# Latent attention of sixteen heads: values stationary and probabilities moving, by blocks of four query tiles

**Trace summary.** How to read it: one execution, slowest core, us unless ns; L and a number is a source line. 1 busy time by engine, 2 the same in 40 slices (tenths; PEclk the granted TensorE clock), 3 DMA queues, 4 the chain that set the end, 5 groups by cost and what they waited for, 6 DMA issues and landing times.

```text
span 785.5 us, 16270 instructions
## 1 busy us (share of the span) xinstructions
PE 730.9 (93%) x5670; PEld 642.7 (82%) x5670; DVE 488.0 (62%) x966; ACT 373.6 (48%) x733; POOL 274.1 (35%) x294
## 2 busy tenths in 40 slices
PE   3969995999999979997899999999999999989898
PEld 3658884789999867785799999999999999989787
DVE  3575765698787624787566555555666666546663
ACT  4336552656666134257545554545454545422440
POOL 5256624344342305475222222222222222301410
PEclk9879999999999989999799999999999999999999
DMA  4024001940000000003000000000000000000001
GB/s 150 1 94 176 3 3 69 253 121 1 0 0 0 1 0 1 1 0 121 1 1 1 0 1 0 0 0 0 0 0 0 0 0 0 1 1 1 1 1 54
DMA packets 6088, 20.81 MB, mean 26 GB/s; under 512 B 864, under 2 KB 4576, under 8 KB 5344
## 3 DMA queue, kind: packets, MB, share of 16 engines
q1 hardware_dynamic: 6048, 20.25, 8.0%
HBM read 19.20 MB, written 1.05 MB: 26 GB/s over the span
## 4 chain that ended last, share of the span: by engine, by line
PE 83%; DVE 8%; ACT 4%; issue 3%; POOL 1%; DMA 1%; SPq 0%; DVEq 0%; ACTq 0%; POOLq 0%
PE PS L863 15%; PE PS L146 10%; PE PS L147 9%; PE PS L148 9%; PE PS L852 8%; PE PS L841 5%; PE PS L836 5%; PE PS L837 5%; PE PS L588 2%; PE PS L297 2%; PE PS L762 1%; PE PS L840 1%; PE PS L202 1%; PE PS L310 1%; DVE VS L1378 1%
## 5 line engine op out<-in xcount | busy, mean ns | idle before, releaser
L936 DVE TENSOR_REDUCE NM<-PS 128x128 f32 (+10 forms) x128 | 96.9, 758 | 89.3 <-PE PS L841 87.8
L863 PE MATMUL PS<-KV,PT 128*128 128x64 f32 x1152 | 142.8, 269 | 0.3 <-DVE QT L943 0.3
L863 PEld LDWEIGHTS PS<-KV,PT 128*128 128x128 f32 x1152 | 138.7, 192 | 0.5 <-DVE QT L943 0.5
L923 ACT ACTIVATE PB<-PS,NM 128x1024 f32<-128x1024 f32 (+1 forms) x64 | 61.1, 955 | 103.9 <-DVE NM L936 103.9
L911 POOL TENSOR_TENSOR QL<-QT,QH 128x1024 fp32r<-128x1024 f32 x15 | 35.4, 2362 | 158.2 <-ACT QH L901 158.2
L836 PE MATMUL PS<-KH,QH 128*128 128x384 f32 (+1 forms) x192 | 76.3, 397 | 6.1 <-DVE KL L1459 6.1
L841 PE MATMUL PS<-KH,QL 128*128 128x384 f32 (+1 forms) x192 | 76.6, 399 | 0.0
L874 DVE COPY PT<-PS 128x512 f32<-128x512 f32 (+3 forms) x128 | 74.6, 583 | 3.1 <-PE PS L852 2.6
L837 PE MATMUL PS<-KL,QH 128*128 128x384 f32 (+1 forms) x192 | 67.3, 351 | 0.0
L561 DVE SCALAR_TENSOR_TENSOR X<-PS,CMB,X 128x256 f32<-128x256 f32 x160 | 65.3, 475 | 0.0
L923 ACT ACTIVATE PBS<-PS,NM 128x128 f32<-128x128 f32 (+1 forms) x64 | 33.7, 527 | 50.8 <-DVE NM L936 33.5
(11 more groups left out here) (270 smaller groups left out, 1799.5 us busy)
## 6 DMA issues: line engine op xcount, KB each, us to landing
WO<-in_wo SPq DMA_DIRECT2D x1, 3072.0 KB, 28.6
UP<-in_up SPq DMA_DIRECT2D x1, 2560.0 KB, 9.4
DOWN<-in_down SPq DMA_DIRECT2D x1, 2560.0 KB, 15.2
WQN<-in_wqn SPq DMA_DIRECT2D x1, 1536.0 KB, 6.1
WV<-in_wv SPq DMA_DIRECT2D x1, 1536.0 KB, 13.7
GU<-in_gu SPq DMA_DIRECT2D x1, 1536.0 KB, 6.3
X<-in_x SPq DMA_DIRECT2D x2, 512.0 KB, 4.0
WRN<-in_wqr SPq DMA_DIRECT2D x1, 1024.0 KB, 30.3
```

What stands on the lines that cost most here:

```text
L863: last = nc.tensor.matmul(PS[:, O_BANK, 0:KVR], PT[:, n % 4, tile(sb % 4)], KV[:, sb, :], start=(sb == 0), stop=(sb == tt))
L923: nc.scalar.activation(p_view(i), s_view(i), ACT.Exp, bias=NM[:, col], accum_out=LS[:, col])\
L936: nc.vector.tensor_reduce(NM[:, bass.ds(8 * h + ORDER[i], 1)], s_view(i), axis=AX.X, op=ALU.max, negate=True)\
```

**Old kernel.**

- time, median of 3 runs: 789.56 us (786.38 to 791.37)
- time of the profiled execution: 787.26 us
- span of the profiled execution: 785.5 us
- TensorE matmuls busy: 730.9 us (93%)
- VectorE busy: 488.0 us (62%)
- ScalarE busy: 373.6 us (48%)
- GpSimd busy: 274.1 us (35%)
- TensorE's share of the chain that ended last: 83%

**Task.**

```python
q_latent = x @ wq_down
kv_latent = x @ wkv_down
q = concatenate([q_latent @ wq_nope, rope(q_latent @ wq_rope)])
k = concatenate([kv_latent @ wk_nope, rope(kv_latent @ wk_rope)])
v = kv_latent @ wv_up
scores = einsum('bthd,bshd->bhts', q, k) / D ** 0.5
scores = where(causal, scores, finfo.min)
probs = softmax(scores, axis=-1)
out = einsum('bhts,bshd->bthd', probs, v).reshape(b, t, H * D)
return out @ wo
```

**Patch.** The eight query tiles of a head become two blocks of four: tiles 7 to 4, then 3 to 0. Of a block the probabilities are transposed by key tile, one group for each key tile with up to four query tiles beside each other (12 groups a head). ScalarE writes the rounded high part of a group (PTH), and VectorE the rest (PTL). The values' high and low parts lie beside each other as one weight of 128 columns (KVHL), and PTH and PTL move past it; so the output comes transposed, with the part of the low values in partitions 64 to 127. ScalarE copies that part to OLO, and VectorE adds it to the other. The reciprocals of the row sums go to DRAM and back, broadcast over partitions, since they now lie along the free axis; GpSimd multiplies by them once for two heads and splits the result for the output product, which needs no transposes any more. The mask and its identity become fp32r from bf16. The probabilities of one block have buffers for one head, not two tiles in turn. Buffers of the feed-forward stage and its loads are moved, and a few semaphores are merged.

The core of the diff, with the removed lines left out (they are printed above):

```diff
+        P1, P0 = place(8, ("P1", [P, 4, T], F32), ("P0", [P, 4, T // 2], F32))
+        PTH, PTL, RLB, KVHL = place(117, ("PTH", [P, 4, 512], F32R), ("PTL", [P, 4, 512], F32R), ("RLB", [P, T], F32),
+                                    ("KVHL", [P, NT, P], F32R))
+        (OLO,) = place(141, ("OLO", [KVR, 512], F32))
+        (QTR,) = place(45, ("QTR", [P, H1, T], F32R))
+        SUMS = nc.dram_tensor("sums", [2, P, NT], F32)
...
+        def unit_tile(i):
+            return NT - 1 - i
         def s_view(i):
+            keys = (unit_tile(i) + 1) * P
+            if i < HIGH:
+                b = 2 * (i % 2)
+                return PS[:, b:b + 2, :].rearrange("p b n -> p (b n)")[:, 0:keys]
+            return PS[:, i - HIGH, 0:keys]
...
+        def p_rows(tt):
+            return P1[:, tt - HIGH] if tt >= HIGH else P0[:, tt]
+        def group_tiles(n):
+            return (n, range(max(HIGH, n), NT)) if n < NT else (n - NT, range(n - NT, HIGH))
+        def group_cols(n):
+            return slice(group_tiles(n)[1][0] % HIGH * P, HIGH * P)
+        def pt_bank(n):
+            return PS[:, PT_BANKS + n % 3, group_cols(n)]
...
+                if isinstance(h, int) and h == 0:
+                    pe.wait_ge(sem("a_hi"), 2)
+                    pe.wait_ge(sem("a_lo"), 2)
+                else:
+                    pe.wait_ge(sem("h_hi"), 2 * h)
+                    pe.wait_ge(sem("h_lo"), 2 * h)
+            if prev := back(h, i, (3, 2, 2, 2, 2, 3, 3, 4)[i], NT):
                 pe.wait_ge(sem("a_p"), 8 * prev[0] + prev[1] + 1)
+            s, tt = s_view(i), unit_tile(i)
+            keys = (tt + 1) * P
             for n0 in range(0, keys, 512):
                 n1 = min(keys, n0 + 512)
                 o = s[:, n0:n1]
...
+                    nc.tensor.matmul(o[:, n1 - n0 - P:n1 - n0], IDR[:, :], MASKR[:, :], start=False, stop=False)
                 last = nc.tensor.matmul(o, QL[:, p, tile(tt)], KH[:, p, n0:n1], start=False, stop=True)
...
+        def a_transpose(pe, h, n):
+            if n == 0:
+                pe.wait_ge(sem("a_p"), 8 * h + HIGH)
+            if n == NT:
+                pe.wait_ge(sem("a_p"), 8 * h + NT)
+            if prev := back(h, n, 3, GROUPS):
+                pe.wait_ge(sem("a_l"), GROUPS * prev[0] + prev[1] + 1)
+            sb, tiles = group_tiles(n)
+            for tt in tiles:
+                last = nc.tensor.transpose(PS[:, PT_BANKS + n % 3, tile(tt % HIGH)], p_rows(tt)[:, tile(sb)], IDF[:, :])
+            last.then_inc(sem("a_t"), 1)
+        def a_values(pe, h, n):
+            if n == 0 and not (isinstance(h, int) and h == 0):
+                pe.wait_ge(sem("a_n"), 2 * h)
+            if n == NT:
+                pe.wait_ge(sem("a_n"), 2 * h + 1)
+            pe.wait_ge(sem("a_l"), GROUPS * h + n + 1)
+            sb, cols = group_tiles(n)[0], group_cols(n)
+            nc.tensor.matmul(PS[:, O_BANK, cols], KVHL[:, sb, :], PTH[:, n % 4, cols], start=(sb == 0), stop=False,
+                             skip_group_check=True)
+            nc.tensor.matmul(PS[:, O_BANK, cols], KVHL[:, sb, :], PTL[:, n % 4, cols], start=False,
+                             stop=(n in (NT - 1, GROUPS - 1)), skip_group_check=True).then_inc(sem("a_o"), 1)
+        def a_group_hi(act, h, n):
+            act.wait_ge(sem("a_t"), GROUPS * h + n + 1)
             if prev := back(h, n, 4, GROUPS):
+                act.wait_ge(sem("a_o"), GROUPS * prev[0] + prev[1] + 1)
+            nc.scalar.copy(PTH[:, n % 4, group_cols(n)], pt_bank(n)).then_inc(sem("a_h"), 1)
+        def a_group_lo(dve, h, n):
+            dve.wait_ge(sem("a_h"), GROUPS * h + n + 1)
+            cols = group_cols(n)
+            nc.vector.tensor_tensor(PTL[:, n % 4, cols], pt_bank(n), f(PTH[:, n % 4, cols]), ALU.subtract)\
+                .then_inc(sem("a_l"), 1)
...
+        def head_split(pool, h, p):
+            src = QT[:, bass.ds(h, 1), :].rearrange("p o t -> p (o t)")
+            r = ring_rows(p)
+            pool_wait(pool, "h_hi", 2 * h - 1)
+            nc.gpsimd.tensor_tensor(QL[:, p, :], src, f(QH[:, p, :]), ALU.subtract).then_inc(sem("h_lo"), 1)
+            pool_wait(pool, "h_lo", 2 * h - 1)
+            pool_wait(pool, "h_hi", 2 * h)
+            nc.gpsimd.tensor_tensor(KL[r, p, :], key_rows(h, p), f(KH[r, p, :]), ALU.subtract).then_inc(sem("h_lo"), 1)
+            pool_wait(pool, "h_lo", 2 * h)
+        def head_high(act, h, p, what):
+            if not (isinstance(h, int) and h == 1):
                 act.wait_ge(sem("a_s"), 8 * (h - 1))
             if what == 0:
+                nc.scalar.copy(QH[:, p, :], QT[:, bass.ds(h, 1), :].rearrange("p o t -> p (o t)")).then_inc(sem("h_hi"), 1)
             else:
...
+        def a_exp(act, h, p, i):
+            first = isinstance(h, int) and h == 0
             act.wait_ge(sem("a_m"), 8 * h + i + 1)
...
+        def a_out_low(act, h, block):
+            act.wait_ge(sem("a_o"), GROUPS * h + (NT if block else GROUPS))
+            if not (isinstance(h, int) and h == 0 and block):
+                act.wait_ge(sem("a_n"), 2 * h + 1 - block)
+            nc.scalar.copy(OLO[:], PS[KVR:P, O_BANK, :]).then_inc(sem("a_ol"), 1)
+        def a_out(dve, h, p, block):
+            dve.wait_ge(sem("a_ol"), 2 * h + 2 - block)
+            dst = QT[ring_rows(p), bass.ds(h - p, 1), 512 * block:512 * block + 512].rearrange("p o t -> p (o t)")
+            nc.vector.tensor_tensor(dst, PS[0:KVR, O_BANK, :], OLO[:], ALU.add).then_inc(sem("a_n"), 1)
+        def a_weights_sum(dve, h, p):
             dve.wait_ge(sem("a_p"), 8 * h + 8)
...
+        def sp_sums(sp, h, p, q):
+            sp.wait_ge(sem("a_rl"), h + 1)
+            if h >= 2:
+                sp.wait_ge(sem("rl_in"), 16 * (h - 1))
+            sp.dma_start(SUMS[p], RL[:, NT * p:NT * p + NT]).then_inc(sem("rl_out"), 16)
+            sp.wait_ge(sem("rl_out"), 16 * (h + 1))
+            if h >= 2:
+                sp.wait_ge(sem("a_on"), 2 * q)
+            row = SUMS[p].rearrange("p t -> (p t)").unsqueeze(0).to_broadcast([DR, T])
+            sp.dma_start(RLB[ring_rows(p), :], row).then_inc(sem("rl_in"), 16)
+        def a_normalise(pool, q):
+            pool_wait(pool, "a_n", 4 * q + 4)
+            pool_wait(pool, "rl_in", 32 * q + 32)
+            o = QT[:, bass.ds(2 * q, 1), :].rearrange("p o t -> p (o t)")
+            by_tile = QT[:, bass.ds(2 * q, 1), :].rearrange("p o (n t) -> p (o n) t", n=NT)
+            hi = QTR[:, bass.ds(2 * q + 1, 1), :].rearrange("p o t -> p (o t)")
+            lo = QTR[:, bass.ds(2 * q, 1), :].rearrange("p o t -> p (o t)")
+            nc.gpsimd.tensor_tensor(by_tile, by_tile, RLB[:].rearrange("p (t n) -> p n t", n=NT), ALU.mult).then_inc(sem("a_on"), 1)
+            pool_wait(pool, "a_on", 2 * q + 1)
+            nc.gpsimd.tensor_copy(hi, o).then_inc(sem("a_on"), 1)
+            pool_wait(pool, "a_on", 2 * q + 2)
+            nc.gpsimd.tensor_tensor(lo, o, f(hi), ALU.subtract).then_inc(sem("o_lo"), 1)
+        def pe_head(pe, h, p, first=False):
+            def turn(*groups):
+                for n in groups:
+                    a_transpose(pe, h - 1, n)
+            def values(*groups):
+                for n in groups:
+                    a_values(pe, h - 1, n)
+            a_scores(pe, h, p, 0)
+            if not first:
+                turn(8, 9)
+                values(6, 7)
+            a_scores(pe, h, p, 1)
+            if not first:
+                turn(10, 11)
+            a_scores(pe, h, p, 2)
+            if not first:
+                values(8, 9)
+            a_scores(pe, h, p, 3)
+            a_scores(pe, h, p, 4)
+            if not first:
+                values(10, 11)
+            a_scores(pe, h, p, 5)
+            a_transpose(pe, h, 0)
+            a_transpose(pe, h, 1)
+            a_scores(pe, h, p, 6)
+            a_scores(pe, h, p, 7)
+            a_transpose(pe, h, 2)
+            a_transpose(pe, h, 3)
+            for n in (0, 2):
+                a_values(pe, h, n)
+                a_values(pe, h, n + 1)
+                a_transpose(pe, h, n + 4)
+                a_transpose(pe, h, n + 5)
+            a_values(pe, h, 4)
+            a_values(pe, h, 5)
+        def pe_last(pe, h):
+            for n in (8, 9):
+                a_transpose(pe, h, n)
+            a_values(pe, h, 6)
+            a_values(pe, h, 7)
+            for n in (10, 11):
+                a_transpose(pe, h, n)
+            for n in range(8, GROUPS):
+                a_values(pe, h, n)
+        def act_head(act, h, p, first=False, final=False):
+            for i in range(HIGH):
+                if not first:
+                    a_group_hi(act, h - 1, NT + i)
+                a_exp(act, h, p, i)
+                if i == 0 and not first:
+                    a_out_low(act, h - 1, 1)
+                if i in (1, 2) and not final:
+                    head_high(act, h + 1, 1 - p, i - 1)
+            for i in range(HIGH):
+                a_exp(act, h, p, HIGH + i)
```

(149 more changed lines are left out.)

215 lines of the change are left out of this document (44 added, 171 removed).

**Estimate beforehand.** It took waits between ScalarE and VectorE, in fixed order, to bound the heads instead of TensorE: about 22.5 us each, 3 more, 16 x 3 = 49 us lost, less 9 in the output stage, giving 829 us (782 to 862).

**Effect.** Run time went up by 1.7%.

The changed kernel took 801.99 us (median of 4, 799.65 to 803.79) where the kernel before, timed beside it, took 788.65 us (786.38 to 791.37). The ratio is 1.0166, with a 95% interval of 1.0122 to 1.021: slower by 13.3 us. The prediction had 829 us, 782 to 862: the direction is right, and the time lies in its range, but it forecast a loss of 40 us, three times the measured one.

The account below looks back on a forecast made before the run.

Parts of the forecast that it names:

- The engine that sets the end changes: Attention heads: TensorE, the limit before, gives way to waits on ScalarE and VectorE in fixed order; 0.72 for slower.
- The places of the waits: First half of a head: second maximum about 3 us after the first, fourth some 1.5 us more, both behind ScalarE copies.
- The head's sum: Sixteen attention heads: about 22.5 us each, 3 more than before, so 49 us lost.
- the walk: One attention head followed through the engines' fixed instruction orders, adding up waits: about 22.5 us a head.
- the second half of a head: Later part of each head: a chain of ScalarE copies and exponentials that no independent matmul fills; no separate length given.
- TensorE's own work: Attention heads: value products gain TensorE 3.5 us, the mask loses perhaps 0.5; 16.5 us a head if nothing else binds.
- The mask in fp32r: TensorE's mask in each head, changed to fp32r: costs perhaps 0.5 us a head.
- The output stage: After the heads: its 64 transposes, 9.5 us, vanish; counted as 9 us less.
- The rival that named 740 us: Attention heads: waits overlap more than walked, TensorE stays the limit at 16.5 to 17 us; chance of faster 0.22.

**Why the prediction was right in direction and three times too large.**

**The main cause of the measured outcome.** The changed kernel is 13.3 us slower (801.99 for 788.65 us) because VectorE takes its instructions in a fixed order in which two of a head's maxima stand behind operations that wait for ScalarE. While they wait, their exponentials cannot start and the low parts behind them come late, and TensorE waits for both. In heads 1 to 14 it waited 41.7 us, where it had waited for nothing before, and 23.3 us once the two maxima stood ahead. With those two maxima moved ahead of the waiting operations, and nothing else changed, the kernel took 773.13 us: 28.9 us less, twice the whole loss, and 0.981 of the kernel before (interval 0.977 to 0.986). With the second maximum alone moved, which stood behind the output addition of the head before, it took 782.41 us, 19.6 us less. The same chain has another link that can be taken out: with ScalarE's two copies for the next head given to GpSimd, and VectorE's order left alone, the kernel took 774.47 us, and with both edits 763.60 us. Heads 1 to 14 show the loss itself: 19.44 us each before, with TensorE busy throughout, and 21.44 us after, with TensorE busy for 86% of the time.

**The engine that sets the end changes: right.** The prediction said that TensorE's saving would not come through, as probabilities must now pass ScalarE and then VectorE in order. TensorE's busy time fell by 27.6 us (730.9 to 703.3) and the span grew by 15.5. Leaving out 12 value matmuls of each head, about 34 us of TensorE's work in all, made the changed kernel only 3.8 us faster. For the engines' order the trace agrees with the Trainium skill, "TensorE: Matmul & The Clock Gate", section "Architectural detail: the array is 16× 32×32, not 1× 128×128", which says that ScalarE and VectorE are strict first-in, first-out queues: a maximum whose scores were ready at 526.96 us started at 528.40, after an addition before which VectorE had idled for 1.55 us.

**The places of the waits: right.** The prediction put the second maximum about 3 us after the first, behind the output addition. Measured, 2.75 us passed from the end of the first (525.65) to the start of the second (528.40). It named the fourth maximum behind the last low part as the other, at 1.5 us. Moved ahead, after the second had been, the fourth started 1.70 us earlier (6.53 us after the first and not 8.23).

**The head's sum: mis-sized, and this is the step that failed.** The prediction took about 22.5 us a head from its walk, 3 more than before, and multiplied by 16: 49 us. Measured were 21.44 us, 2.0 more, and only for heads 1 to 14. The distance divides so: 14 heads at 1.06 us too much are 15 us. Heads 0 and 15 were counted as 6.1 us of loss; head 0 and its later start cost 1.7 us, and head 15 gained 3.2 us: 7.6 us. With 1.8 us in the output stage that is the whole distance between 40 and 15.6 us of span.

Two things in the walk come out differently in the traces. It added delays at full length: moving the fourth maximum ahead made it start 1.70 us earlier, but the head only 0.90 us shorter, so that 0.8 us of this delay had been absorbed. For the second maximum, 1.41 us earlier gave 1.38. And it called the second half of a head a chain that no independent matmul fills. That half is 9.77 us long, and in its last 5.3 us every step of the chain that ended last is a matmul (start, us, what):

```profile
540.28 0.50 PE PS L874
540.78 0.23 PE PS L876
541.01 0.77 PE PS L863 x7
...
545.28 0.30 PE PS L850
```

The making of the low parts follows close behind there, for leaving out their matmuls gave only 0.23 us a head. The prediction gives no length for the second half, so how the 1.06 us divide between the two stays open.

**TensorE's own work: not far off, by an estimate.** The prediction had 16.5 us a head if nothing else binds. The trace has 18.09 us busy in a head of 21.18, and still 17.2 us (34.39 in 37.44 us for two) where most waits were removed, but these are not work alone. A 512-column matmul is shown as 0.40 us (from 522.96) while the next one starts after 0.23, so that each wait hides part of itself behind a modelled end. The same TensorE instructions are 256.95 us busy in heads 1 to 14 of the changed kernel and 244.05 us with the maxima moved ahead. By the distances between starts, 36 transposes at 0.11 us, 23,040 columns of scores and values at 0.23 us for 512, eight masks at 0.06 us and the slower matmuls behind float32 work and masks (six and eight a head, by 0.09 and 0.05 us: 541.53 to 541.85 and 523.94 to 524.23 us are two of them, of 512 columns) make about 16 us. That is an estimate; no run has a head without waits.

The terms of that sum were right in the main. Sixteen matmuls of the value product before take 1.90 us with the end of the last, and 1.70 us from start to start (500.95 to 502.65): 72 are 7.7 us, and with 4.1 us for the new ones the gain is 3.5, as the prediction has it, though its own 8 less 4.2 would be 3.8. The mask in fp32r, put at 0.5 us a head without a row behind it, costs nothing: mask and the matmul behind it, of 256 columns, took 0.24 us before (500.60 to 500.84 us) and 0.24 us after (536.99 to 537.23).

Busy time of matmuls overstates TensorE here. The Trainium skill, "Perfetto Trace Analysis", section "Identifying the Most-Contended Engine", says that it is not a good measure of how close a kernel is to the roofline, and names the busy share of weight loads, beside the utilisation, in its place. The trace agrees: the weight loads are busy for 14.27 us of that head of 21.18 (67%) and for 17.80 of a head of 19.44 before (92%), where the matmuls' 85% and 100% lie closer together.

**The output stage: right, a little low.** The prediction took 9 us off for the 64 transposes that vanish. The stretch from the last value product to the last transposes of the next normalisation fell from 40.03 to 29.20 us, 10.8 us: with the transposes (9.5 us) went TensorE's wait of 1.7 us for GpSimd's division. The new trip of the row sums through DRAM and GpSimd's three passes over the last pair cost TensorE nothing there: it has no wait for GpSimd or for a DMA in this stretch.

**The rival that named 740 us** let TensorE stay the limit. It needed the waits to overlap more than they do; with both edits (maxima ahead, high parts on GpSimd) the kernel came to 763.60 us, and a head to 18.69 us.

**Open.** What share of a head's remaining 18.69 us could be won by letting the transposes start before the fourth exponential was not tried. Why head 15 became 3.2 us shorter while the others became longer was not looked into either.

**What to carry to other kernels.**

When work is moved to an engine with idle time, check where in that engine's fixed order each new wait stands, not the sum of its busy time: one addition that waits 1.55 us ahead of a maximum cost 1.38 us in each head, and 19.6 of 802 us in all. Put first what others wait for, and last what only stores a result. An experiment that reorders alone is cheap and tells a chain from a full engine, and so does leaving out work of the busiest engine. In a walk, a delay can cost less than its length: of 1.70 us at the fourth maximum, 0.90 reached the end of the head. And when a walked stage is multiplied by its number of turns, take the first and the last turn by themselves.

**What the runs showed of the hardware that was not expected.**

A granted clock below full can cost nothing where TensorE isn't the limit. Heads of the changed kernel, from first maximum to first maximum (length, busy time and instructions of each engine, granted clock, where below 1.00 is a mix of 1.2 and 2.4 GHz):

```profile
395.82:417.21 21.39, 19.85 (x106) 17.17 (x105) 13.14 (x23) 14.44 (x32) 4.71 (x2) 0.84 0.05 13
438.52:459.68 21.16, 18.07 (x106) 14.25 (x105) 13.11 (x24) 14.39 (x32) 4.73 (x2) 1.00 0.05 15
545.60:567.36 21.76, 19.17 (x106) 15.49 (x105) 13.39 (x24) 14.61 (x32) 11.14 (x5) 0.92 0.04 12
588.52:610.28 21.76, 18.16 (x106) 14.17 (x105) 13.38 (x23) 14.62 (x32) 11.15 (x5) 1.00 0.04 12
610.28:631.42 21.14, 19.14 (x106) 15.61 (x105) 13.10 (x23) 14.39 (x32) 4.72 (x2) 0.92 0.05 13
```

A longer head took 21.76 us at 0.92 as at 1.00, and a shorter one 21.14 us at 0.92 and 21.16 at 1.00; TensorE's busy time rose by 1 us and ate into the waits. In the first row, at 0.84, a shorter head took 21.39 us, 0.2 more than the others of its kind, with 1.8 us more busy time.

How fast a narrow fp32r matmul of 128 columns passes depends on its neighbours. Behind a wide one, the mask holds the engine for 0.06 us, a quarter of the 0.23 us of 512 columns (523.88 to 523.94, and 522.96 to 523.19). Where several narrow ones follow each other, each with its own weights, the distance is 0.11 us (starts at 531.52, 531.63 and 531.74 us), half the rate. Of the float32 value products before, of 64 columns, eight needed 16 instructions and 1.90 us.

The first fp32r matmul of 512 columns behind float32 work holds the engine for 0.31 us and not 0.23, in both kernels (504.30 to 504.61 before, behind value products; 541.53 to 541.85 after, behind transposes). Behind a wait it is much the same, with no float32 work before it (530.66 to 531.00 us after).
